# A chain of small stages between attention and experts: projection turned, a norm's root applied later, less filler work on TensorE

## The edit

The projection swaps its operands, so that channels stand on partitions: 16 products of 128 columns in place of 8 of 256. Its gated result `oo` then is the stationary operand of the projection back as it stands, without the four transposes and the two copies `ooT`. The filler products ahead of the first norm's transposes go, the one between the transposes of `oo` goes, and of the three after the projection back one stays. ScalarE takes the bias and scale of `x2T` ahead of the scaled copies of `w_out`, and expert 3's high half moves behind the sigmoids. VectorE takes the low half of expert 2 behind the gates, of expert 3 behind `xmT_lo`, of expert 4 behind the first expert's product.

The last norm passes on `xm = x - mean` without its root. `rstd` is computed beside it and enters in the router's logits, in the scale of Silu and in `top_r`. The sum with the residual gives the mean by its accumulator (in units of 1/256), and GpSimd scales it back to `x2` for the end.

```diff
@@ -66,7 +66,7 @@
 
     R_TURN = 5
     V_AT = 4
-    WARM = (5, 3, 3)
+    WARM = (5, 1)
 
     E_AT = (SLOTS - 4, SLOTS - 1)
     WK_AT = (4, 6, 16)
...
@@ -466,6 +468,8 @@
             inv_root(pool, 1, 1)
             inv_root(pool, 2, 0)
             inv_root(pool, 3, 0)
+            pool.tensor_scalar(out=x2[:, :], in0=x2s[:, :], scalar1=float(DM), scalar2=0.0, op0=ALU.mult,
+                               op1=ALU.add).then_inc(x2_ready, 1)
 
 
         @block.tensor
@@ -703,42 +707,31 @@
             pe.wait_ge(ld_wout, 16)
             for n in range(2):
                 turn_w_out(n)
-            busy = w_out_sb[:, 0, :]
-            keep_warm(WARM[1], busy, bank[0])
             pe.wait_ge(ln_ready, 2)
             for a in range(DA):
                 nc.tensor.transpose(x_bank[a][:, 0:T], xn2[:, P * a:P * a + P], ident[:, :]).then_inc(xT_turned, 1)
             pe.wait_ge(xT_out_v, 1)
             pe.wait_ge(xT_out_a, 1)
             pe.wait_ge(pre_v, by(WIN0 + 3, "v"))
-            pe.wait_ge(pre_a, by(WOUT0 + 1, "a"))
+            pe.wait_ge(pre_a, by(WIN0 + 3, "a"))
 
             for i in range(2):
                 for dst, w0 in ((g_bank[i], DI + i * HI), (z_bank[i], i * HI)):
-                    for a in range(DA):
-                        last = nc.tensor.matmul(dst[:, 0:HI], x2T[:, a, :], w_inT[:, a, w0:w0 + HI],
-                                                start=(a == 0), stop=(a == DA - 1))
+                    for c in range(HI // P):
+                        for a in range(DA):
+                            last = nc.tensor.matmul(dst[:, T * c:T * c + T], w_inT[:, a, w0 + P * c:w0 + P * c + P],
+                                                    x2T[:, a, :], start=(a == 0), stop=(a == DA - 1))
                     last.then_inc(pr_done, 1)
-            def turn_oo(i):
-                pe.wait_ge(oo_ready, i + 1)
-                for n in range(2):
-                    last = nc.tensor.transpose(x_bank[i][:, P * n:P * n + T], oo[:, P * (2 * i + n):P * (2 * i + n) + P],
-                                               ident[:, :])
-                last.then_inc(ooT_done, 1)
-
-            turn_oo(0)
-            keep_warm(1, w_out_sb[:, 0, 0:DM])
+
+            pe.wait_ge(pre_a, by(WOUT0 + 1, "a"))
             for n in range(DI // P):
                 if n % 2 == 0:
-                    pe.wait_ge(ooT_ready, n // 2 + 1)
-                last = nc.tensor.matmul(o_bank[:, 0:DM], ooT[:, n, :], w_outT[:, n, :],
+                    pe.wait_ge(oo_ready, n // 2 + 1)
+                last = nc.tensor.matmul(o_bank[:, 0:DM], oo[:, P * n:P * n + T], w_outT[:, n, :],
                                         start=(n == 0), stop=(n == DI // P - 1))
-                if n == 0:
-                    turn_oo(1)
             last.then_inc(mo_done, 1)
 
-
-            keep_warm(WARM[2], busy)
+            keep_warm(WARM[1], w_out_sb[:, 0, :])
             pe.wait_ge(ln_ready, 3)
             for dst in (d_bank, x_bank[0]):
                 for a in range(DA):
@@ -951,28 +944,28 @@
                 w_in_out(n)
             act.wait_ge(y_done, Y_ALL)
             gate_up_high(EW)
-            act.wait_ge(dtw_ready, 1)
-            for n in range(2):
+
+            def w_out_out(n):
                 act.wait_ge(pre_t, WOUT0 + n + 1)
                 for i in (2 * n, 2 * n + 1):
                     last = nc.scalar.activation(w_outT[:, i, :], pre_bank[(WOUT0 + n) % 2][:, DM * (i % 2):DM * (i % 2) + DM],
                                                 ACT.Copy, scale=dt_c[:, i:i + 1])
                 last.then_inc(pre_a, 1)
-            gate_up_high(EW + 1)
+
             act.wait_ge(xT_turned, 2)
             act.wait_ge(gamma_ready, 1)
             nc.scalar.activation(x2T[:, 1, :], x_bank[1][:, 0:T], ACT.Identity, bias=beta_c[:, 1:2],
                                  scale=gamma_c[:, 1:2]).then_inc(xT_out_a, 1)
+            act.wait_ge(dtw_ready, 1)
+            for n in range(2):
+                w_out_out(n)
             for i in range(2):
                 for k in (1, 0):
                     act.wait_ge(clip_done, 2 * i + 2 - k)
                     nc.scalar.activation(sg[:, k, i * HI:i * HI + HI], zc[:, k, i * HI:i * HI + HI],
                                          ACT.Sigmoid).then_inc(sig_done, 1)
-            for i in range(2):
-                act.wait_ge(ooT_done, i + 1)
-                nc.scalar.activation(flat(ooT[:, 2 * i:2 * i + 2, :]), x_bank[i][:, 0:2 * P], ACT.Copy).then_inc(ooT_ready, 1)
             nc.scalar.preload_act_table(ACT.Exp)
-            for e in range(EW + 2, WS):
+            for e in range(EW + 1, WS):
                 gate_up_high(e)
             act.wait_ge(xT_turned, 3)
             nc.scalar.activation(flat(xmT_hi[:, :, :]), d_bank[:, 0:DM], ACT.Copy).then_inc(xh_ready, 1)
@@ -981,6 +974,7 @@
             act.wait_ge(lg_max, 1)
             nc.scalar.activation(ex[:, :], lg[:, :], ACT.Exp, bias=lstat[:, 1:2]).then_inc(lg_exp, 1)
             nc.scalar.preload_act_table(ACT.Silu)
+            act.wait_ge(rstd_ready, 4)
             for e in range(E + TL):
                 if e >= TL:
                     i = e - TL
@@ -994,7 +988,8 @@
                     act.wait_ge(gu_done, e + 1)
                     if e >= 2:
                         act.wait_ge(act_ready, e - 1)
-                    nc.scalar.activation(silu_g[:, e % 2, :], gu_bank[e % GU][:, 0:I], ACT.Silu).then_inc(silu_done, 1)
+                    nc.scalar.activation(silu_g[:, e % 2, :], gu_bank[e % GU][:, 0:I], ACT.Silu,
+                                         scale=rstd[:, 0:1]).then_inc(silu_done, 1)
                 if e + WS < E:
                     gate_up_high(e + WS)
 
@@ -1218,7 +1213,6 @@
             dve.wait_ge(rstd_ready, 3)
             link(normed(y1[:, :], x1[:, :], 0))
             nc.vector.tensor_tensor(out=s1[:, :], in0=x1[:, :], in1=y1[:, :], op=ALU.add).then_inc(s1_ready, 1)
-            gate_up_low(EW)
 
             def clipped(i, k):
                 dve.wait_ge(pr_done, 2 * i + 2 - k)
@@ -1246,27 +1240,28 @@
             clipped(1, 0)
             gate_part(1)
             z_part(1)
-            gate_up_low(EW + 1)
+            gate_up_low(EW)
             dve.wait_ge(s1_ready, 1)
             dve.wait_ge(mo_done, 1)
-            link(nc.vector.tensor_tensor(out=x2[:, :], in0=o_bank[:, 0:DM], in1=s1[:, :], op=ALU.add))
-            ln_stats(x2[:, :])
+            link(nc.vector.tensor_tensor_reduce(out=x2s[:, :], in0=o_bank[:, 0:DM], in1=s1[:, :], scale=1.0 / DM,
+                                                scalar=0.0, op0=ALU.add, op1=ALU.add, accum_out=mean[:, :]))
+            nc.vector.tensor_scalar(out=xm[:, :], in0=x2s[:, :], scalar1=float(DM), scalar2=mean[:, :],
+                                    op0=ALU.mult, op1=ALU.subtract).then_inc(ln_ready, 1)
+            dve.wait_ge(ln_ready, 3)
+            ln_stats(xm[:, :])
             with_eps(0, EPS)
-            dve.wait_ge(rstd_ready, 4)
-            normed(xm[:, :], x2[:, :], 0).then_inc(ln_ready, 1)
-            for e in range(EW + 2, WS):
-                gate_up_low(e)
-
             dve.wait_ge(xh_ready, 1)
             nc.vector.tensor_tensor(out=flat(xmT_lo[:, :, :]), in0=d_bank[:, 0:DM],
                                     in1=flat(xmT_hi[:, :, :]).bitcast(F32), op=ALU.subtract).then_inc(xl_ready, 1)
-
+            gate_up_low(EW + 1)
 
 
             dve.wait_ge(lg_done, 1)
             dve.wait_ge(ld_bias, 16)
-            link(nc.vector.tensor_tensor_reduce(out=lg[:, :], in0=l_bank[:, 0:E], in1=bias_bc[:, :], scale=1.0,
-                                                scalar=-3.0e38, op0=ALU.add, op1=ALU.max, accum_out=lstat[:, 0:1]))
+            dve.wait_ge(rstd_ready, 4)
+            link(nc.vector.scalar_tensor_tensor(out=lg[:, :], in0=l_bank[:, 0:E], scalar=rstd[:, 0:1], in1=bias_bc[:, :],
+                                                op0=ALU.mult, op1=ALU.add))
+            link(nc.vector.tensor_reduce(out=lstat[:, 0:1], in_=lg[:, :], axis=AX.X, op=ALU.max))
             nc.vector.tensor_scalar(out=lstat[:, 1:2], in0=lstat[:, 0:1], scalar1=-1.0, scalar2=None,
                                     op0=ALU.mult).then_inc(lg_max, 1)
             dve.wait_ge(before_made, 2)
@@ -1281,19 +1276,23 @@
             dve.wait_ge(lg_exp, 1)
             link(nc.vector.scalar_tensor_tensor(out=top[:, :], in0=rank[:, :], scalar=float(TOP_K), in1=ex[:, :],
                                                 op0=ALU.is_lt, op1=ALU.mult))
+            link(nc.vector.tensor_scalar(out=top_r[:, :], in0=top[:, :], scalar1=rstd[:, 0:1], scalar2=None, op0=ALU.mult))
             for e in range(E):
                 dve.wait_ge(silu_done, e + 1)
                 if e > AR - 2:
                     dve.wait_ge(at_done, e - AR + 2)
                 nc.vector.scalar_tensor_tensor(out=acts[:, e % AR * I:(e % AR + 1) * I], in0=silu_g[:, e % 2, :],
```

(19 more changed lines are left out.)

## The program it belongs to

```python
x = x + xattn(layernorm(x), ctx)          # 16 heads, 2048 keys

# second part ("attn"): 256 -> 2 x 512 -> 256
xn = (x - mu) * rsqrt(var + eps) * gamma + beta   # of layernorm(x)
projected = einsum('bsd,ed->bse', xn, W_in)       # 1024 wide
z, gate = split(projected, 2)
out = z * sigmoid(clip(z)) * softmax(-dt) * silu(clip(gate))
x = x + einsum('bse,de->bsd', out, W_out) + identity

# third part: 16 experts, width 224, the best 4 of each row
logits = layernorm(x) @ router_w.T + expert_bias
g, u = xn @ gate_proj[k], xn @ up_proj[k]
x = x + sum_k weight_k * (silu(g) * u) @ down_proj[k]
```

## Baseline

| what | before |
|---|---|
| median of three runs | 256.81 us |
| the profiled execution's own time | 256.93 us |
| its span in the trace | 255.2 us |
| PE busy | 247.4 us (97%) |
| DVE busy | 177.6 us (70%) |
| ACT busy | 162.9 us (64%) |
| TensorE clock granted | 9 tenths or more in all 40 slices, 1.00 in every stretch asked for |
| share of PE in the chain that ended last | 89% |

### One profiled run, no edit

How to read it: one execution, slowest core, us unless ns; L and a number is a source line. 1 busy time by engine, 2 the same in 40 slices (tenths; PEclk the granted TensorE clock), 3 DMA queues, 4 the chain that set the end, 5 groups by cost and what they waited for, 6 DMA issues and landing times.

```text
span 255.2 us, 4108 instructions
## 1 busy us (share of the span) xinstructions
PE 247.4 (97%) x1271; PEld 201.1 (79%) x1271; DVE 177.6 (70%) x484; ACT 162.9 (64%) x497; POOL 37.2 (15%) x109
## 2 busy tenths in 40 slices
PE   6999999999999999999999999999999989999995
PEld 5775768788888888888888888888888655988884
DVE  0775785698877876886866978667659486676631
ACT  2677987678678567457562585648546845876522
POOL 3730274134025000206000000000000100000000
PEclk9999999999999999999999999999999999999999
DMA  5999300744444404413454044049996900000000
GB/s 187 399 386 348 107 0 6 322 144 195 170 168 164 166 5 167 155 30 145 167 205 170 13 155 164 4 124 380 378 350 181 317 3 0 0 0 3 3 0 21
DMA packets 21350, 37.64 MB, mean 148 GB/s; under 512 B 2369, under 2 KB 17745, under 8 KB 18897
## 3 DMA queue, kind: packets, MB, share of 16 engines
q1 hardware_dynamic: 21184, 37.13, 41.5%
q10 hardware_dynamic: 144, 0.26, 0.3%
HBM read 37.12 MB, written 0.26 MB: 146 GB/s over the span
## 4 chain that ended last, share of the span: by engine, by line
PE 89%; POOL 4%; DVE 2%; DMA 2%; issue 2%; ACT 1%; POOLq 0%; ACTq 0%
PE bank L503 11%; PE bank L608 11%; PE bank L505 11%; PE bank L504 11%; PE bank L628 6%; PE bank L626 6%; PE bank L627 6%; PE bank L785 5%; PE bank L667 3%; PE bank L545 3%; PE bank L756 3%; PE bank L758 3%; PE bank L757 3%; PE bank L485 2%; PE bank L490 2%; DMA ctx_sb<-in_ctx 2%
## 5 line engine op out<-in xcount | busy, mean ns | idle before, releaser
L906 ACT ACTIVATE pT_hi<-bank 128x512 fp32r<-128x512 f32 x63 | 37.3, 597 | 38.5 <-PE bank L608 38.4
L1164 DVE TENSOR_TENSOR pT_lo<-bank,pT_hi 128x512 fp32r<-128x512 f32 x63 | 43.4, 690 | 24.0 <-ACT pT_hi L906 23.2
L1120 DVE CUSTOM_DVE_ANT_0 prob<-bank,rbc 128x512 f32<-128x512 f32 x64 | 43.2, 685 | 1.5
L925 ACT ACTIVATE bank<-bank 128x128 f32<-128x128 f32 x128 | 34.3, 270 | 13.7 <-PE bank L505 13.2
L608 PE MATMUL bank<-ident,prob 128*128 128x128 f32 x256 | 38.3, 272 | 0.0
L608 PEld LDWEIGHTS bank<-ident,prob 128*128 128x128 f32 x256 | 31.5, 140 | 8.2 <-DVE pT_lo L1164 0.4
L1103 DVE BATCH_NORM_STATS2 bn<-bank 128x6 f32<-128x128 f32 x128 | 28.5, 285 | 12.4 <-PE bank L505 12.3
L626 PE MATMUL bank<-pT_hi,ctx_hi 128*128 128x512 f32 (+1 forms) x65 | 30.5, 470 | 0.0
L858 ACT ACTIVATE prob<-prob,nmax 128x2048 f32<-128x2048 f32 x15 | 30.0, 2000 | 0.0
L503 PE MATMUL bank<-wk_hi,ctxT_hi 128*128 128x512 f32 x64 | 28.1, 439 | 0.0
L505 PE MATMUL bank<-wk_hi,ctxT_lo 128*128 128x512 f32 x64 | 25.6, 400 | 0.0
(11 more groups left out here) (171 smaller groups left out, 437.1 us busy)
## 6 DMA issues: line engine op xcount, KB each, us to landing
rbc<-rk_rows SPq DMA_DIRECT2D x16, 1024.0 KB, 4.7
dww<-in_L_ffn_down_proj SPq DMA_DIRECT2D x2, 1792.0 KB, 13.6
guw<-in_L_ffn_gate_proj SPq DMA_DIRECT2D x4, 672.0 KB, 5.6
guw<-in_L_ffn_up_proj SPq DMA_DIRECT2D x4, 672.0 KB, 6.9
wq_sb<-in_L_xattn_Wq SPq DMA_DIRECT2D x1, 2048.0 KB, 10.6
wo<-in_L_xattn_Wo SPq DMA_DIRECT2D x1, 2048.0 KB, 17.7
ctx_sb<-in_ctx SPq DMA_DIRECT2D x4, 256.0 KB, 4.9
wv<-in_L_xattn_Wv SPq DMA_DIRECT2D x1, 1024.0 KB, 12.2
```

The source lines that it names most:

```text
L906: nc.scalar.activation(pT_hi[:, m % PT, :], t_bank[m % 2][:, :], ACT.Copy).then_inc(hi_done, 1)
L925: last = nc.scalar.activation(kj, kj, ACT.Square, accum_out=ssq[:, g, j, t:t + 1])
L1120: nc.vector.tensor_tensor_reduce(out=prob[g % 2][:, j, c0], in0=s_bank[n % 3][:, :], in1=rbc[h % 2][:, c0], scale=1.0, scalar=-3.0e38, op0 ...
L1164: nc.vector.tensor_tensor(out=pT_lo[:, m % PT, :], in0=t_bank[m % 2][:, :], in1=pT_hi[:, m % PT, :].bitcast(F32), op=ALU.subtract).then_in ...
```

## Measured

Run time went down by 1.5%.

The changed kernel takes 253.07 us, the median of four runs (251.81 to 253.75), against 256.87 us before (256.73 to 256.95): a ratio of 0.9849, 95% interval 0.9818 to 0.9879. It is faster by 3.80 us, or 1.5%. The profiled execution took 251.81 us, the shortest of the four, with a span of 250.1 us in the trace.

What follows compares the result with a forecast made beforehand. The prediction took 202 to 217.5 us as latency-bound, one tile passing between engines. Gains of 1.7, 1.0 and 1.3 us, minus 0.1, start the experts 3.9 us earlier; less 0.4, net 3.5: 253.3 us, range 252.3 to 254.7.

Steps and rivals of the forecast that it cites:

- four terms: Between 202 and 217.5 us, four changes on the chain of waits together start the experts 3.9 us earlier.
- Filler ahead of the transposes, and ScalarE's queue: Norm's output to projection: without filler and with x2T's ACT part no longer queued, the projection starts about 1.7 us earlier.
- The projection itself: Projection: 32 instructions take about 3.7 us, as 16 of 256 did; VectorE's moved low half buys little; minus 0.1.
- the eight instructions in 1.06 us: Projection term: eight earlier instructions of 128 columns took 1.06 us, cited for 32 taking about 3.7.
- Gated product straight into the projection back: After the last gated product: it feeds TensorE directly, without the second ooT copy ending 0.9 us later; gain about 1.0 us.
- Last norm without its root: Sum to end of xm: a sum with accumulator and one subtraction take about 1.05 us, not 2.36; gain 1.3.
- Given back: First experts: VectorE work ahead of their products and Silu's later table make TensorE wait an estimated 0.4 us.
- The forecast's strongest way to the other side: Chain and first experts: idle TensorE gets its lower clock, products double, about 6 us more, about 259 us; slower given 0.05.

## Review

### Why the prediction was right

The forecast was 253.3 us, in a range of 252.3 to 254.7; 253.07 us were measured. It held that the stretch between attention and experts is a chain of waits, that four terms together shorten it by 3.9 us, and that 0.4 us are given back. The traces show 3.97 and 0.29. That the sum came so close owes something to errors that offset each other: the term of the last norm was 0.24 us too small, that of the gated product 0.13 too large.

The main cause of the measured outcome is that the chain from the first norm's output to the first expert product fell from 14.68 to 10.71 us, while TensorE works through the experts behind it in nearly the same time as before (35.91 against 35.62 us). Three parts carry it, with 1.64, 0.87 and 1.54 us, and the projection gives 0.08 of that back.

- **Filler ahead of the transposes, and ScalarE's queue: forecast 1.7, measured 1.64 us.** TensorE was in filler products when the norm's output came. With three filler products put back alone, the projection started 2.73 us behind the norm in place of 1.09, and the kernel took 254.43 us (256.17 for the kernel before, run beside it). The forecast counted the order on ScalarE as needed too, and it is: with the old order put back alone the projection started 1.10 us later. The two waits stand beside each other: with both put back it started 2.72 us behind the norm.
- **The projection itself: forecast 0.1 lost, measured 0.08.** 32 instructions of 128 columns took 3.81 us, 16 of 256 had taken 3.69. The forecast's 3.7 does not follow from the eight instructions in 1.06 us that it names first, which in proportion make 4.24; the 16 wider ones were the better guide. Taking VectorE's low half away from ahead of the clips bought 0.04 us at most: from the end of the projection to the last gated product it took 1.98 us before and 1.94 after.
- **Gated product straight into the projection back: forecast 1.0, measured 0.87.** With the projection turned back alone, the last product came to the sum in 2.26 us in place of 1.34, and the kernel took 253.69 us (256.46 before, beside it). That run also showed 0.31 us more behind the norm, because the copies pushed ScalarE's other work into the way.
- **Last norm without its root: forecast 1.3, measured 1.54.** The term was too small: sum and subtraction took 0.82 us from start to end, not 1.05. With the root put back ahead alone, the stretch took 2.37 us and the kernel 254.35 us (256.17 before, beside it). Two of the three filler products behind the projection back had to go for that, by an estimate that no run tested: the three took 2.58 us before, and from 209.16 us, where the one that stayed begins in the changed kernel, they would have ended at 211.74, 1.45 us behind the norm's result.
- **Given back: forecast 0.4, measured 0.29; which of its reasons carries it is only partly shown.** The forecast named expert 3's low half and two more small operations ahead of the first expert's gated product, Silu's later table, and expert 4's low half. With the root put back, the low halves kept their new places, and the part behind the first expert product took 35.55 us, no more than the 35.62 of before. So the new places of the low halves cost nothing by themselves. They do take up slack, though: the router's logits start 0.58 us behind the first expert product, where before they started 0.19 us behind it (217.60 less 217.41), because VectorE is still in expert 3's low half. The root's operations add their delay on top, and the 0.36 us that come back without them are the cost of both together. A kernel with the root applied late and the low halves elsewhere was not run.

That TensorE does wait there is seen in the timeline of the changed kernel, where PEld is TensorE's weight load, `gu_lo` a low half, `lg` the logits and `acts` the gated product:

```profile
211.58 1.08 DVE L1147 TENSOR_TENSOR gu_lo<-guw,gu_hi 128x896 fp32r<-128x896 f32 x1
...
212.58 0.23 DVE L1262 SCALAR_TENSOR_TENSOR lg<-bank,rstd,bias_bc 128x16 f32<-128x16 f32 x1
...
214.85 0.45 ACT L991 ACTIVATE silu_g<-bank,rstd 128x224 f32<-128x224 f32 x1
...
215.42 0.45 DVE L1284 SCALAR_TENSOR_TENSOR acts<-silu_g,top_r,bank 128x224 f32<-128x224 f32 x1
215.78 1.08 DVE L1147 TENSOR_TENSOR gu_lo<-guw,gu_hi 128x896 fp32r<-128x896 f32 x1
215.92 0.14 PEld L770 LDWEIGHTS bank<-ident,acts 128*128 128x128 f32 x1 [0.34 <-DVE acts L1284]
...
217.28 0.20 PEld L770 LDWEIGHTS bank<-ident,acts 128*128 128x128 f32 x2 [0.18 <-DVE acts L1284]
```

and in that of the kernel before, where no such wait stands:

```profile
217.41 0.45 PE L756 MATMUL bank<-gu_hi,xmT_hi 128*128 128x448 f32 x1
...
217.60 0.17 DVE L1268 CUSTOM_DVE_ANT_0 lg<-bank,bias_bc 128x16 f32<-128x16 f32 x1 [0.53 <-PE bank L750]
...
220.10 0.45 DVE L1288 SCALAR_TENSOR_TENSOR acts<-silu_g,top,bank 128x224 f32<-128x224 f32 x1 [0.21 <-ACT silu_g L997]
```

The first expert's gated product ends 3.87 us behind its first product; before it was 3.14 (220.55 less 217.41), and with the root put back 3.52 (217.86 less 214.34). The first 0.38 us, which expert 3's low half brings, are covered by products of the next experts; the next 0.35, which the root's operations bring, are not, and TensorE waits 0.34 us. The second wait, 0.18 us, ends with the second expert's gated product, which stands on VectorE behind expert 4's low half (215.78 to 216.86 us), as the forecast had said; with the root put back this low half stands in the same place and TensorE does not wait.

The page "ScalarE: Activation LUTs" of the Trainium skill, in its section "What ACT_TABLE_LOAD costs", says that each operand that is a pointer to one value per partition adds about 93 ns to an activation. The rows agree: Silu with the root as its scale takes 0.45 us, and without it 0.36.

The forecast's strongest way to the other side was the lower clock: TensorE idle for about a third of the chain, products at half rate, about 259 us. In the changed kernel TensorE was idle for 1.82 of the chain's 10.71 us, and the granted clock stayed at 1.00 in the whole chain, and in all four runs as a mean. With the last filler products behind the projection back left out as well, it was idle for 3.11 of 10.71 us, and in the profiled run the clock was 1.00 even then. The danger is real all the same: with ScalarE's old order put back and no filler, the clock fell to 0.50 inside the projection. There it cost 1.63 us, not 6, as it was over before the experts began. The change escapes that because the new order on ScalarE closes the gap that the filler used to fill: 0.60 us ahead of the projection in place of 1.70.

### What to carry to other kernels

Filler products that keep TensorE's clock up were worth their time here only while there was a gap for them to fill. Find what makes the gap (here other work queued on ScalarE ahead of a copy that TensorE waits for), move that, and take the filler away in the same step. With all else as changed, and against old order and filler together (chain 12.34 us), moving the work alone gained nothing (12.35), taking the filler away alone lost 1.10 us (13.44), and both together gained 1.63 (10.71).

In a chain on one tile, count what each step must know. The scale of a norm can be applied after the products that use it, and a result that stands on the partitions that the next product contracts needs no transposes; but what is moved behind can cost there: 0.36 of the 1.54 us here, on a router's path whose slack other moved work had already used.

When times of one kernel spread by more than the effect, compare distances inside the traces: they repeated to 0.05 us where the times did not repeat to 1 us.

### What the runs showed of the hardware

**The clock fell after a short gap, and late, but not after every gap of that length.** With ScalarE's old order put back and no filler, TensorE had been idle for 1.70 us at a stretch when the clock was lowered to 0.50; and it was lowered when products were running again. With filler up to the transposes, or with idle stretches of only 0.71 and 0.60 us, it stayed at 1.00. But with the last norm's root put back ahead, TensorE stood still for 1.67 us at a stretch, and the clock stayed at 1.00 there too. In that run filler products had kept it at work right up to the stretch; in the other the stretch came behind 0.72 us of idling and two transposes. So a gap of almost the same length brought the low clock in one place and not in another; what decides is open. Two of the ten runs with ScalarE's old order show a mean clock of 1.000, and they took 255.19 and 255.40 us, in the middle of the other eight (254.11 to 256.00); what took from them what the clock should have given is not shown.

**The start of unchanged code differs by 1.4 us.** TensorE's products of 512 columns in the first microseconds, first in the profiled run of before:

```profile
9.61 0.63 PE L503 MATMUL bank<-wk_hi,ctxT_hi 128*128 128x512 f32 x1
10.03 0.63 PE L504 MATMUL bank<-wk_lo,ctxT_hi 128*128 128x512 f32 x1
```

and then in that of after:

```profile
8.58 0.40 PE L507 MATMUL bank<-wk_hi,ctxT_hi 128*128 128x512 f32 x1
8.81 0.40 PE L508 MATMUL bank<-wk_lo,ctxT_hi 128*128 128x512 f32 x1
```

They follow each other by 0.42 us there and by 0.23 here, in code that the change does not touch; in the first trace they come to the faster rate from about 11 us on. Of the eight profiled runs two have the fast start (after, and the projection turned back), and their `xn` is there at 201.29 and 201.35 us, that of the six others at 202.07 to 202.73. The records give a granted clock of 1.00 for both stretches, so that this is the lower clock is only argued, from the ratio. The page "TensorE: Matmul & The Clock Gate" of the Trainium skill says under "What's actually happening" that the gate starts throttled, is released by activity, and that its watching does not begin anew with a kernel, so that the point of release moves from run to run; the two starts agree with that. What would make the fast start certain was not tried.
